# Cross-attention over 257 keys: scores made in two halves around the attend products, heads summed per batch, the output one slot later

## The chip, the cores and the metric

The kernel runs on one core of one Trainium2 chip. The time is the device time of one execution in microseconds (us), as the median of several runs.

## The reference

The program is a four-layer model over 128 batches of 32 tokens with 128 features. Layers 1 and 2 have each a cross-attention against a context of 257 keys per batch, with 16 heads of 8 features. Cut to what matters here, for one batch:

```
q = x @ Wq (+ bq)        # 32 x 128; 16 heads of 8
k = ctx @ Wk (+ bk)      # 257 x 128
v = ctx @ Wv (+ bv)      # 257 x 128
p = softmax(q k^T (+ mask)) per head   # 32 x 257
x = x + concat_heads(p @ v) @ Wo + bo
```

In layer 1 the keys and queries are also normalized, and the kernel makes the keys in a stage ahead and stores them; in layer 2 the keys are made inside and a mask over the 257 keys is added.

## The kernel before

The function `cross_attention` runs twice: as stage `l1x_att` (keys `KA` given, loaded by DMA) and as stage `l2x_att` (keys made inside, mask added). Each works through the 128 batches in slots, one for each batch, as a software pipeline: `slot(n, c, k)` does for batch n+1 the scores, for batch n the softmax factors, for n-1 the turning (transposing) of the probabilities, for n-2 the product with the values, for n+2 the keys and values. The number c = n % 4 is the place in a group of four batches, k = n // 4 the group. `run_slots4` writes the first and last slots out and runs the middle as a hardware loop over groups of four slots. The order of instructions on each engine is the order in that engine's own `slot` function; the engines meet in semaphores (`after` and `wait_ge`), and `made(n)` is the count that says that batch n is done.

TensorE, in a slot: `scores` (four products of 32 rows each, one for each quarter of the array's rows, into the four banks of `pS`; in `l2x_att` four more for the mask), `attend` (16 weight loads of 32 columns into `pO`), for c = 1 `turn_tails`, in `l2x_att` `keys`, two times four transposes in `turn`, for c = 0 `last_keys`, two value products in `values`, and for c = 1 `output` of the group before, which adds two products into the columns `X` of `pO`. float32 products take two matmul instructions and two weight loads each.

VectorE: `factors` (reciprocals of the sums), for c = 2 `add`, four `maxima`, `own_head` (the part of the attend product that belongs to each row's own head, into `own`), for c = 1 `keep_tails` and `sum_heads` (one reduction over all four batches of the group), in `l2x_att` `keys` (adds the bias and stores to `kT`), `keep_turned`.

ScalarE: four exponentials with their sums (`exponentials`, prob from pS), one copy of the turned probabilities, one copy of the values, and for c = 0 the copy of the last-key product. GpSimd: `scale` (the probabilities times their factors, 1.9 us), the tails, the masked queries of two batches ahead (`queries`), the bias for c = 0 and `last_values` for c = 1. SyncE asks for context and keys two slots ahead.

`scores` waits until all four exponentials of the batch before are done, since there is one set of four banks:

```
after(pe, p_made, n - 1)
for j in range(R):
```

## Time and profile before

| | |
|---|---|
| median of three timed runs | 3913.97 us (3908.17 to 3917.47) |
| profiled execution, its time | 3910.4 us |
| its span, first to last instruction | 3908.6 us |
| mean granted TensorE clock over the span | 0.887 |
| busy share of the span: TensorE, VectorE, ScalarE, GpSimd | 76%, 63%, 52%, 50% |
| stage `l1x_att`, first to last TensorE work | about 816 to 1281 us |
| stage `l2x_att`, first to last TensorE work | about 1836 to 2379 us |

The two stages together are about a quarter of the span. In the rows, PE is TensorE's matmuls, PEld its weight loads, DVE VectorE, ACT ScalarE, POOL GpSimd. The order of time merges instructions of one line that follow each other; xN says how many. Idle time and what ended it stand in brackets.

### The profile page before, as it was taken

What the parts mean: (1) busy time and instruction counts of PE and PEld (TensorE: products, weight loads), DVE (VectorE), ACT (ScalarE), POOL (GpSimd) and SP (SyncE); (2) the same over time, 40 slices, a digit from 0 to 9 for tenths busy, and PEclk for the clock granted to TensorE, in tenths of its full rate; (3) what the DMA queues carried; (4) which work ended last, traced back from release to release, by engine and by line L of the source; (5) the groups of instructions that cost most, each with busy time, mean ns of one, the idle gap of its engine ahead of it and who ended that gap; (6) DMA issues with size and microseconds to landing.
All of it is one profiled execution on the core that took longest, in us unless ns stands there. A gap on an engine that the chain in (4) does not pass through costs nothing. (4 is left out here: it accounts for less than half of the span.)

```text
span 3908.6 us, 79627 instructions
## 1 busy us (share of the span) xinstructions
PE 2978.2 (76%) x23619; PEld 2035.7 (52%) x23619; DVE 2481.4 (63%) x6469; ACT 2048.3 (52%) x6345; POOL 1967.2 (50%) x1964
## 2 busy tenths in 40 slices
PE   6969586778888597585999995888862558858957
PEld 4759434456666485453666663333322336735645
DVE  6856686667777573343777775989875213447862
ACT  5535405567777454233666664545431124548953
POOL 4630205667777693062565654888860441116720
PEclk9979798989999798797999998999985778978978
DMA  3300002322222000111111112434331127900000
GB/s 99 88 25 0 6 1 68 97 66 73 75 75 71 8 2 6 57 47 44 31 32 31 32 31 67 148 134 140 137 112 62 27 44 201 215 6 3 2 7 22
DMA packets 138838, 233.70 MB, mean 60 GB/s; under 512 B 28652, under 2 KB 100623, under 8 KB 137848
## 3 DMA queue, kind: packets, MB, share of 16 engines
q1 hardware_dynamic: 130488, 221.61, 19.4%
q0 software_dynamic: 8128, 9.45, 1.4%
q8 instruction: 102, 1.67, 0.2%
q14 instruction: 120, 0.98, 0.1%
HBM read 200.44 MB, written 13.71 MB: 55 GB/s over the span
## 5 line engine op out<-in xcount | busy, mean ns | idle before, releaser
L2433 POOL TENSOR_TENSOR l2x_att_prob<-l2x_att_prob,l2x_att_rs 128x1024 f32<-128x1024 f32 x128 | 242.5, 1895 | 214.1 <-DVE l2x_att_rs L2665 214.1
L3202 PE MATMUL l2a_pY<-l2a_hc,ident 128*128 128x512 f32 x512 | 273.2, 672 | 91.4 <-POOL l2a_hc L3121 57.0
L2433 POOL TENSOR_TENSOR l1x_att_prob<-l1x_att_prob,l1x_att_rs 128x1024 f32<-128x1024 f32 x128 | 242.6, 1895 | 136.8 <-DVE l1x_att_rs L2665 136.8
L3091 POOL TENSOR_TENSOR l2a_dbu<-l2a_dx,l2a_BC 128x1024 f32<-128x1024 f32 x128 | 298.6, 2354 | 20.7 <-PE l2a_pY L3202 10.6
L2622 ACT ACTIVATE l2x_att_prob<-l2x_att_pS,l2x_att_nmx 128x257 f32<-128x257 f32 x512 | 236.3, 475 | 115.4 <-DVE l2x_att_nmx L2660 115.4
L2622 ACT ACTIVATE l1x_att_prob<-l1x_att_pS,l1x_att_nmx 128x257 f32<-128x257 f32 x512 | 236.3, 475 | 102.9 <-DVE l1x_att_nmx L2660 102.8
L3219 ACT ACTIVATE l2a_pA<-l2a_dl,l2a_A 128x512 f32<-128x512 f32 x256 | 174.6, 689 | 187.7 <-DVE l2a_pH L3325 112.7
L2660 DVE TENSOR_REDUCE l2x_att_nmx<-l2x_att_pS 128x1 f32<-128x257 f32 x512 | 182.0, 418 | 110.3 <-PE l2x_att_pS L2537 110.3
L3325 DVE TENSOR_TENSOR_SCAN l2a_pH<-l2a_pA,l2a_dbu 128x512 f32<-128x512 f32 x192 | 224.8, 1217 | 23.4 <-POOL l2a_dbu L3091 12.3
L2660 DVE TENSOR_REDUCE l1x_att_nmx<-l1x_att_pS 128x1 f32<-128x257 f32 x512 | 182.0, 418 | 85.7 <-PE l1x_att_pS L2532 85.7
L3202 PEld LDWEIGHTS l2a_pY<-l2a_hc,ident 128*128 128x128 f32 x512 | 103.5, 211 | 252.6 <-issue 119.4
L1963 ACT ACTIVATE l3a_att_prob<-l3a_att_pS,l3a_att_nmx 128x128 f32<-128x128 f32 x512 | 179.6, 397 | 8.2 <-DVE l3a_att_nmx L2000 4.1
L1874 POOL TENSOR_TENSOR l3a_att_prob<-l3a_att_prob,l3a_att_rs 128x512 f32<-128x512 f32 x128 | 130.5, 1042 | 56.3 <-DVE l3a_att_rs L2021 56.3
L2207 POOL TENSOR_SCALAR l1x_KA<-l1x_k_y,l1x_k_cols 128x257 f32<-128x257 f32 x128 | 118.3, 942 | 52.7 <-DVE l1x_k_y L2329 52.7
L2548 PE MATMUL l1x_att_pT<-ident,l1x_att_prob 128*128 128x128 f32 x1024 | 140.8, 281 | 0.0
L2548 PE MATMUL l2x_att_pT<-ident,l2x_att_prob 128*128 128x128 f32 x1024 | 132.9, 273 | 0.0
L2548 PEld LDWEIGHTS l2x_att_pT<-ident,l2x_att_prob 128*128 128x128 f32 x1024 | 119.7, 141 | 13.4 <-issue 0.6
L2532 PE MATMUL l1x_att_pS<-l1x_att_kT,l1x_att_qb 32*128 32x257 f32 x1024 | 93.7, 434 | 42.8 <-ACT l1x_att_prob L2622 42.7
L248 ACT ACT_TABLE_LOAD x10 | 12.8, 1283 | 208.0 <-PEq L85 193.6
L3332 DVE TENSOR_TENSOR l2a_hc<-l2a_pH,l2a_BC 128x512 f32<-128x512 f32 x192 | 121.8, 676 | 0.0
L2548 PEld LDWEIGHTS l1x_att_pT<-ident,l1x_att_prob 128*128 128x128 f32 x1024 | 110.4, 142 | 21.1 <-issue 19.5
L1963 ACT ACTIVATION_READ_ACCUMULATOR l3a_att_prob<-l3a_att_pS,l3a_att_nmx 128x1 f32 x512 | 120.9, 236 | 0.0
(741 smaller groups left out, 8988.2 us busy)
## 6 DMA issues: line engine op xcount, KB each, us to landing
l2a_BC<-l2a_rows SPq DMA_DIRECT2D x128, 512.0 KB, 3.8
l3x_att_ctn<-ctx_n SPq DMA_DIRECT2D x32, 576.0 KB, 14.3
l0x_att_kvs<-ctx_t SPq DMA_DIRECT2D x32, 514.0 KB, 3.5
l1x_k_xin<-ctx_t SPq DMA_DIRECT2D x32, 514.0 KB, 3.5
l1x_att_ctx<-ctx_t SPq DMA_DIRECT2D x128, 128.5 KB, 2.1
l1x_att_kT<-l1x_KA SPq DMA_DIRECT2D x128, 128.5 KB, 2.2
l2x_att_ctx<-ctx_t SPq DMA_DIRECT2D x128, 128.5 KB, 2.1
l3x_att_ctx<-ctx_t SPq DMA_DIRECT2D x32, 514.0 KB, 12.5
```

Source lines behind the costliest of these rows:

```text
L1874: pool.tensor_tensor(x, x, bc(rs[:, n % 2, R * j:R * j + R], 2, P), ALU.mult).then_inc(scaled, 1)
L1963: last = act.activation(prob[:, n % 3, h, :], pS[:, j, h % R * P:(h % R + 1) * P], ACT.Exp, bias=nmx[:, n % 2, h:h + 1], accum_out=sums[:, ...
L2207: pool.tensor_scalar(parts[i].dst[:, piece(n, u)], y[:, n % 3, u, 0:width(n)], cols[i][:, 0:1], None, ALU.add).then_inc(done, 1)
L2433: pool.tensor_tensor(p, p, bc(rs[:, b, :], 2, LAST), ALU.mult).then_inc(scaled, 1)
L2548: last = pe.transpose(pT[h][:, j * P:(j + 1) * P], prob[:, b, j, h * P:(h + 1) * P], env.ident[:, :])
L2622: last = act.activation(prob[:, b, j, 0:KEYS], pS[:, j, 0:KEYS], ACT.Exp, bias=nmx[:, b, j:j + 1], accum_out=sums[:, b, j:j + 1])
L2660: dve.tensor_reduce(nmx[:, b, j:j + 1], pS[:, j, 0:KEYS], AX.X, ALU.max, negate=True).then_inc(m_made, 1)
L3091: pool.tensor_tensor(dbu[:, u % 3], dx[:, g % 2], bc(BC[:, u % RING, 0, :], 1, NC), ALU.mult).then_inc(dbu_made, 1)
L3202: last = pe.matmul(pY[c][:, :], env.ident[:, :], hc[:, u % 3, c, :], start=False, stop=n == NS - 1)
L3219: act.activation(pA[c][:, :], dl[:, g % 2, c, :], ACT.Exp, scale=A[:, c, n:n + 1]).then_inc(da_made, 1)
L3325: dve.tensor_tensor_scan(h, pA[c][:, :], dbu[:, u % 3, c, :], 0.0, ALU.mult, ALU.add).then_inc(h_made, 1)
L3332: dve.tensor_tensor(hc[:, u % 3, c, :], pH[c][:, :], BC[:, u % RING, 1, :], ALU.mult).then_inc(hc_dve, 1)
```

## The change

The four score products of a batch are made in two calls of two: rows 0 to 63 of the array at the start of the slot, rows 64 to 127 behind `attend`. Each half waits only for the two exponentials of the batch before that read the same banks, and `s_made` and `p_made` count halves. VectorE's maxima are in two pairs, with `factors` and `own_head` between them. `own` holds two batches instead of four, and `sum_heads` runs at the end of every slot over one batch. `output` moves from the end of slot c = 1 to slot c = 2, between `attend` and the second half of the scores. In `l2x_att` VectorE's `keys` stands right behind the second pair of maxima, `keep_tails` and `add` behind it. GpSimd makes the queries of two batches ahead before it scales.

```diff
@@ -2373,7 +2373,7 @@
         nmx, sums, rs = (st.sb(n, [P, 4, R]) for n in ("nmx", "sums", "rs"))
-        own = st.sb("own", [P, R, BT, S])
+        own = st.sb("own", [P, 2, R, S])
         loads = [(wv[:, :], w.wv), (wo[:, :], w.wo), (bo[:, :], w.bo.to_broadcast([P, D])),
@@ -2423,7 +2423,7 @@
                 def queries(n, b):
-                    after(pool, s_made, n - 2)
+                    after(pool, s_made, 2 * (n - 2) + 1)
                     pool.tensor_tensor(qb[:, b % 2], bc(QT[:, bass.ds(n * S, S)], 1, R), bc(env.m4[:, :], 2, S),
@@ -2446,12 +2446,12 @@
                 def slot(n, c, k):
+                    if inside(n + 2):
+                        queries(n + 2, c + 2)
                     if inside(n):
...
                             tails(c, k)
-                    if inside(n + 2):
-                        queries(n + 2, c + 2)
                     if c == 0 and inside(n):
@@ -2468,7 +2468,7 @@
                     if KA is not None:
-                        after(sp, s_made, n - 2)
+                        after(sp, s_made, 2 * (n - 2) + 1)
                     sp.dma_start(ctx[:, c % 2, 0:KEYS], env.a.ctx_t[:, bass.ds(n * KEYS, KEYS)]
@@ -2519,20 +2519,21 @@
-                def scores(n, c, k):
+                def scores(n, c, k, u):
                     b = (c + 1) % 2
-                    pe.wait_ge(q_made, made(n))
-                    if KA is None:
-                        pe.wait_ge(k_kept, made(n))
-                    else:
-                        pe.wait_ge(k_landed[b], landed_count(c, k, 1))
-                    after(pe, p_made, n - 1)
-                    for j in range(R):
+                    if u == 0:
+                        pe.wait_ge(q_made, made(n))
+                        if KA is None:
+                            pe.wait_ge(k_kept, made(n))
+                        else:
+                            pe.wait_ge(k_landed[b], landed_count(c, k, 1))
+                    after(pe, p_made, 2 * (n - 1) + u)
+                    for j in (2 * u, 2 * u + 1):
                         r = slice(32 * j, 32 * j + 32)
...
                     if masked:
-                        for j in range(R):
+                        for j in (2 * u, 2 * u + 1):
                             r = slice(32 * j, 32 * j + 32)
@@ -2554,7 +2555,7 @@
                     after(pe, own_made, n - 1)
-                    if b == 0:
+                    if b == 1:
                         after(pe, added, k - 1)
@@ -2563,7 +2564,7 @@
                 def output(g):
-                    pe.wait_ge(osum_made, made(g))
+                    pe.wait_ge(osum_made, made(4 * g + 3))
                     pe.matmul(X, osum[:, :, :].rearrange("p b q -> p (b q)"), wo[:, :], start=True, stop=False)
@@ -2572,13 +2573,17 @@
                     if inside(n + 1):
-                        scores(n + 1, c, k)
+                        scores(n + 1, c, k, 0)
                     if c == 1 and inside(n - 5):
...
                         turn_tails()
+                    if c == 2 and inside(n - 6):
+                        output(k - 1)
+                    if inside(n + 1):
+                        scores(n + 1, c, k, 1)
                     if inside(n + 2) and KA is None:
@@ -2592,9 +2597,6 @@
                         values(n + 2, c, k)
-                    if c == 1 and inside(n - 5):
-                        output(k - 1)
-
                 run_slots4(pe, slot, B, -2, 3)
@@ -2621,7 +2623,8 @@
                                               bias=nmx[:, b, j:j + 1], accum_out=sums[:, b, j:j + 1])
-                    last.then_inc(p_made, 1)
+                        if j % 2:
+                            last.then_inc(p_made, 1)
@@ -2654,19 +2657,19 @@
-                def maxima(n, b):
-                    dve.wait_ge(s_made, made(n))
-                    for j in range(R):
+                def maxima(n, b, u):
+                    dve.wait_ge(s_made, made(2 * n + u))
+                    for j in (2 * u, 2 * u + 1):
                         dve.tensor_reduce(nmx[:, b, j:j + 1], pS[:, j, 0:KEYS], AX.X, ALU.max, negate=True
...
                 def factors(n, b):
-                    dve.wait_ge(p_made, made(n))
+                    dve.wait_ge(p_made, made(2 * n + 1))
                     dve.reciprocal(rs[:, b, :], sums[:, b, :]).then_inc(rs_made, 1)
...
                     dve.wait_ge(k_made, made(n))
-                    after(dve, s_made, n - 2)
+                    after(dve, s_made, 2 * (n - 2) + 1)
                     dve.tensor_scalar(kT[:, c % 2, 0:KEYS], pKV[:, 0:KEYS], cols[:, 0:1], None, ALU.add
@@ -2676,11 +2679,9 @@
-                def sum_heads(k):
-                    dve.wait_ge(own_made, made(4 * k + 3))
-                    after(dve, out_made, k - 1)
-                    dve.tensor_reduce(osum[:, :, :].rearrange("p b q -> p (b q)"),
-                                      own[:, :, :, :].rearrange("p h b q -> p (b q) h"), AX.X, ALU.add
+                def sum_heads(n, b):
+                    dve.wait_ge(own_made, made(n))
+                    dve.tensor_reduce(osum[:, b, :], own[:, b % 2].rearrange("p h q -> p q h"), AX.X, ALU.add
                                       ).then_inc(osum_made, 1)
@@ -2693,13 +2694,13 @@
                     if b == 0:
-                        after(dve, osum_made, k - 1)
+                        after(dve, out_made, k - 1)
                     o, m = O.rearrange("p (h q) -> p h q", q=S), bc(env.m4[:, :], 2, S)
                     if KA is None:
-                        dve.scalar_tensor_tensor(out=own[:, :, b, :], in0=o, scalar=cols[:, 1:2], in1=m, op0=ALU.add,
+                        dve.scalar_tensor_tensor(out=own[:, b % 2], in0=o, scalar=cols[:, 1:2], in1=m, op0=ALU.add,
                                                  op1=ALU.mult).then_inc(own_made, 1)
                     else:
-                        dve.tensor_tensor(own[:, :, b, :], o, m, ALU.mult).then_inc(own_made, 1)
+                        dve.tensor_tensor(own[:, b % 2], o, m, ALU.mult).then_inc(own_made, 1)
@@ -2708,21 +2709,24 @@
                 def slot(n, c, k):
+                    if inside(n + 1):
+                        maxima(n + 1, (c + 1) % 4, 0)
                     if inside(n):
                         factors(n, c)
+                    if inside(n - 2):
+                        own_head(n - 2, (c - 2) % 4, k if c >= 2 else k - 1)
+                    if inside(n + 1):
+                        maxima(n + 1, (c + 1) % 4, 1)
+                    if inside(n + 2) and KA is None:
+                        keys(n + 2, c)
+                    if c == 1 and inside(n - 5):
+                        keep_tails(k - 1)
                     if c == 2 and inside(n - 6):
                         add(k - 1)
-                    if inside(n + 1):
-                        maxima(n + 1, (c + 1) % 4)
-                    if inside(n - 2):
-                        own_head(n - 2, (c - 2) % 4, k if c >= 2 else k - 1)
-                    if c == 1 and inside(n - 5):
-                        keep_tails(k - 1)
-                        sum_heads(k - 1)
-                    if inside(n + 2) and KA is None:
-                        keys(n + 2, c)
                     if inside(n - 1):
                         keep_turned(n - 1, (c - 1) % 4)
+                    if inside(n - 2):
+                        sum_heads(n - 2, (c - 2) % 4)
```

On TensorE, at the slots c = 1 (its end) and c = 2 of the loop of `l2x_att`: ahead of the change the value products (`pKV<-wv,ctx`), the output (L2567, L2570), one block of scores with its mask (`pS`), attend (`pO<-probT,v`), the keys (`pKV<-ctx,wk`) and the turns (`pT`).

```order
L2508 MATMUL l2x_att_pKV<-l2x_att_wv,l2x_att_ctx 128x128 x2
L2567 MATMUL l2x_att_pO<-l2x_att_wo,l2x_att_osum 128x128
L2570 MATMUL l2x_att_pO<-l2x_att_mt,l2x_att_pbd 128x128
L2532 MATMUL l2x_att_pS<-l2x_att_kT,l2x_att_qb 128x257 x4
L2537 MATMUL l2x_att_pS<-l2x_att_mask_b,l2x_att_sel_b 128x257 x4
L2561 MATMUL l2x_att_pO<-l2x_att_probT,l2x_att_v 32x128 x8
L2495 REGISTER_ALU
L2497 MATMUL l2x_att_pKV<-l2x_att_ctx,l2x_att_wk 128x257
L2548 MATMUL l2x_att_pT<-ident,l2x_att_prob 128x128 x8
```

The same place in the changed kernel:

```order
L2508 MATMUL l2x_att_pKV<-l2x_att_wv,l2x_att_ctx 128x128 x2
L1449 ISA
L2533 MATMUL l2x_att_pS<-l2x_att_kT,l2x_att_qb 128x257 x2
L2538 MATMUL l2x_att_pS<-l2x_att_mask_b,l2x_att_sel_b 128x257 x2
L2562 MATMUL l2x_att_pO<-l2x_att_probT,l2x_att_v 32x128 x8
L2568 MATMUL l2x_att_pO<-l2x_att_wo,l2x_att_osum 128x128
L2571 MATMUL l2x_att_pO<-l2x_att_mt,l2x_att_pbd 128x128
L1449 REGISTER_ALU
L2533 MATMUL l2x_att_pS<-l2x_att_kT,l2x_att_qb 128x257 x2
L2538 MATMUL l2x_att_pS<-l2x_att_mask_b,l2x_att_sel_b 128x257 x2
L2495 REGISTER_ALU
L2497 MATMUL l2x_att_pKV<-l2x_att_ctx,l2x_att_wk 128x257
```

The block of four score products has become two blocks of two, one on each side of attend, and the output stands between attend and the second.

On VectorE, in the same loop: ahead of the change the end of slot c = 1, with the sum over the group (`osum<-own`, 128x128), and the start of slot c = 2, with the four maxima (`nmx<-pS`) and the keys of the slot before (`kT<-pKV`).

```order
L2699 SCALAR_TENSOR_TENSOR l2x_att_own<-l2x_att_pO,l2x_att_cols,m 128x4x32
L1449 REGISTER_ALU
L2676 TENSOR_TENSOR l2x_att_pbd<-l2x_att_pO,l2x_att_batch 128x128
L2682 TENSOR_REDUCE l2x_att_osum<-l2x_att_own 128x128
L2668 REGISTER_ALU
L2670 TENSOR_SCALAR l2x_att_kT<-l2x_att_pKV,l2x_att_cols 128x257
L2687 ISA
L2689 COPY l2x_att_probT<-l2x_att_pT 128x512
L2665 RECIPROCAL l2x_att_rs<-l2x_att_sums 128x4
L2708 ISA
L2708 TENSOR_TENSOR X<-X,l2x_att_pO 128x128
L2660 TENSOR_REDUCE l2x_att_nmx<-l2x_att_pS 128x1 x4
```

Slot c = 2 of the changed kernel, whole:

```order
L2663 TENSOR_REDUCE l2x_att_nmx<-l2x_att_pS 128x1 x2
L2668 RECIPROCAL l2x_att_rs<-l2x_att_sums 128x4
L2700 SCALAR_TENSOR_TENSOR l2x_att_own<-l2x_att_pO,l2x_att_cols,m 128x128
L2661 REGISTER_ALU
L2663 TENSOR_REDUCE l2x_att_nmx<-l2x_att_pS 128x1 x2
L2671 REGISTER_ALU
L2673 TENSOR_SCALAR l2x_att_kT<-l2x_att_pKV,l2x_att_cols 128x257
L2709 ISA
L2709 TENSOR_TENSOR X<-X,l2x_att_pO 128x128
L2690 COPY l2x_att_probT<-l2x_att_pT 128x512
L2684 TENSOR_REDUCE l2x_att_osum<-l2x_att_own 128x32
```

The keys follow the second pair of maxima directly, own_head stands between the pairs, and every slot ends with a sum over one batch (128x32).

## Rows read from the trace of the kernel before

**Rows 1.** Busy time by stretch: us, busy (instructions) of each engine, granted clock, DMA.
```profile
815.00:835.00 20.00, 15.61 (x110) 10.69 (x110) 8.26 (x25) 11.77 (x41) 9.35 (x12) 0.56 0.27 81
880.00:1240.00 360.00, 310.07 (x4035) 232.96 (x4028) 279.10 (x790) 279.91 (x1047) 255.10 (x306) 1.00 0.26 75
1920.00:2340.00 420.00, 381.49 (x4598) 279.46 (x4597) 315.36 (x886) 288.28 (x1040) 252.55 (x303) 1.00 0.12 32
```

**Rows 2.** Order of time in `l1x_att`, one slot: start us, length us, what.
```profile
1006.64 0.72 PE L2532 MATMUL l1x_att_pS<-l1x_att_kT,l1x_att_qb 32*128 32x257 f32 x8 [0.46 <-ACT l1x_att_prob L2622]
...
1007.43 0.76 DVE L2660 TENSOR_REDUCE l1x_att_nmx<-l1x_att_pS 128x1 f32<-128x257 f32 x2 [0.63 <-PE l1x_att_pS L2532]
...
1007.89 0.48 ACT L2622 ACTIVATE l1x_att_prob<-l1x_att_pS,l1x_att_nmx 128x257 f32<-128x257 f32 x1 [0.54 <-DVE l1x_att_nmx L2660]
```

**Rows 3.** Order of time in `l1x_att`, TensorE's weight loads alone.
```profile
1006.64 0.31 PEld L2532 LDWEIGHTS l1x_att_pS<-l1x_att_kT,l1x_att_qb 32*128 32x128 f32 x8 [0.65 <-ACT l1x_att_prob L2622]
1007.29 0.38 PEld L2561 LDWEIGHTS l1x_att_pO<-l1x_att_probT,l1x_att_v 128*32 128x32 f32 x16 [0.33 <-issue]
1007.86 0.85 PEld L2548 LDWEIGHTS l1x_att_pT<-ident,l1x_att_prob 128*128 128x128 f32 x8 [0.20 <-issue]
1008.69 0.30 PEld L2520 LDWEIGHTS l1x_att_pKV<-l1x_att_wo,l1x_att_vm 128*128 128x128 f32 x2
1008.91 0.53 PEld L2508 LDWEIGHTS l1x_att_pKV<-l1x_att_wv,l1x_att_ctx 128*128 128x128 f32 x4
...
1011.19 0.15 PEld L2514 LDWEIGHTS l1x_att_pO<-ident,l1x_att_tail 32*32 32x32 f32 x8 [0.20 <-issue]
1011.38 0.86 PEld L2548 LDWEIGHTS l1x_att_pT<-ident,l1x_att_prob 128*128 128x128 f32 x8
...
1013.58 0.30 PEld L2567 LDWEIGHTS l1x_att_pO<-l1x_att_wo,l1x_att_osum 128*128 128x128 f32 x2 [0.85 <-DVE l1x_att_osum L2682]
...
1014.22 0.31 PEld L2532 LDWEIGHTS l1x_att_pS<-l1x_att_kT,l1x_att_qb 32*128 32x128 f32 x8
...
1020.77 0.31 PEld L2532 LDWEIGHTS l1x_att_pS<-l1x_att_kT,l1x_att_qb 32*128 32x128 f32 x8 [0.65 <-ACT l1x_att_prob L2622]
```

**Rows 4.** Order of time in `l2x_att`, TensorE's weight loads alone.
```profile
2103.97 0.31 PEld L2532 LDWEIGHTS l2x_att_pS<-l2x_att_kT,l2x_att_qb 32*128 32x128 f32 x8
...
2104.72 0.38 PEld L2561 LDWEIGHTS l2x_att_pO<-l2x_att_probT,l2x_att_v 128*32 128x32 f32 x16 [0.32 <-issue]
2105.30 0.30 PEld L2497 LDWEIGHTS l2x_att_pKV<-l2x_att_ctx,l2x_att_wk 128*128 128x128 f32 x2 [0.20 <-issue]
2105.62 1.01 PEld L2548 LDWEIGHTS l2x_att_pT<-ident,l2x_att_prob 128*128 128x128 f32 x8
2106.96 0.52 PEld L2508 LDWEIGHTS l2x_att_pKV<-l2x_att_wv,l2x_att_ctx 128*128 128x128 f32 x4 [0.33 <-DVE l2x_att_kT L2670]
2107.68 0.32 PEld L2532 LDWEIGHTS l2x_att_pS<-l2x_att_kT,l2x_att_qb 32*128 32x128 f32 x8 [0.20 <-issue]
...
2111.06 0.53 PEld L2508 LDWEIGHTS l2x_att_pKV<-l2x_att_wv,l2x_att_ctx 128*128 128x128 f32 x4
2111.71 0.31 PEld L2532 LDWEIGHTS l2x_att_pS<-l2x_att_kT,l2x_att_qb 32*128 32x128 f32 x8
...
2128.32 0.31 PEld L2532 LDWEIGHTS l2x_att_pS<-l2x_att_kT,l2x_att_qb 32*128 32x128 f32 x8
```

**Rows 5.** Order of time in `l2x_att`, VectorE alone.
```profile
2104.84 1.42 DVE L2660 TENSOR_REDUCE l2x_att_nmx<-l2x_att_pS 128x1 f32<-128x257 f32 x4 [0.89 <-PE l2x_att_pS L2537]
...
2106.43 0.48 DVE L2670 TENSOR_SCALAR l2x_att_kT<-l2x_att_pKV,l2x_att_cols 128x257 f32<-128x257 f32 x1
...
2114.37 1.05 DVE L2682 TENSOR_REDUCE l2x_att_osum<-l2x_att_own 128x128 f32<-128x512 f32 x1
```

**Rows 6.** Order of time in `l2x_att`, TensorE's matmuls alone.
```profile
2105.30 0.70 PE L2497 MATMUL l2x_att_pKV<-l2x_att_ctx,l2x_att_wk 128*128 128x257 f32 x2
2105.84 0.38 PE L2548 MATMUL l2x_att_pT<-ident,l2x_att_prob 128*128 128x128 f32 x2
```

## The prediction

> **What bounds the kernel now.** The changed function runs twice, as stage `l1x_att` (about 815 to 1281 us) and stage `l2x_att` (about 1836 to 2379 us). I read first the busy time by stretch, then in each stage the order of time of TensorE's weight loads, since a load's start says when TensorE turns to the next block, and then who was waited for.
>
> No engine is full in either stage. In 360 us of the first loop TensorE is busy 310.07 us, VectorE 279.10, ScalarE 279.91, GpSimd 255.10; in 420 us of the second 381.49, 315.36, 288.28 and 252.55 [rows 1]. In `l1x_att` the reader is to see a ring of three engines: the scores start only after ScalarE's last exponential (TensorE idle 0.46 us), VectorE's maxima start 0.79 us after the scores (0.63 idle), ScalarE's first exponential 0.46 us after that (0.54 idle) [rows 2]. A group of four batches takes 1020.77 - 1006.64 = 14.13 us [rows 3]. In `l2x_att` it takes 2128.32 - 2111.71 = 16.61 us, and there the value products also wait for the kept keys (0.33 us before L2508) [rows 4], which VectorE makes only behind all four maxima [rows 5].
>
> So waits set the pace now, but TensorE is near its own limit, and the question is what the change makes its own work come to.
>
> **TensorE's work, block by block.** From one block's first weight load to the next block's, where nothing waits, `l1x_att` shows [rows 3]: scores 7.29 - 6.64 = 0.65 us; attend 7.86 - 7.29 = 0.57; turns 8.69 - 7.86 = 0.83; the last-key product 8.91 - 8.69 = 0.22; turning of the tails 11.38 - 11.19 = 0.19; the output 14.22 - 13.58 = 0.64. Two value products up to the scores behind them are 2111.71 - 2111.06 = 0.65 [rows 4]. `l2x_att` has scores with their mask at 4.72 - 3.97 = 0.75, attend 0.58, keys 5.62 - 5.30 = 0.32; its turns' loads take 1.01, of which I take 0.98 as the way to the values. The edge of the loop costs another 0.72 - 0.65 = 0.07, from 2106.96 to 2107.68 [rows 4].
>
> **The half scores.** Four 32-row products go at the same time: their eight matmul instructions span 0.72 us [rows 2], and a single key product over all 128 rows, as wide (257 columns), in two instructions spans 0.70 [rows 6]. So four quarter-array products cost what one product costs, and two of them will cost that too: each half is 0.65 us (0.75 with mask), not half of it. The number of instructions does not change; TensorE gains one whole block in each slot. It stands between attend and the turns (or keys), so it has both a change of array layout ahead and one behind, as the present block has; that is the row I size it by. Bounds: nothing of fill and drain, which leaves the streaming, 5.84 - 5.30 = 0.54 from the key product to the turn behind it [rows 6] less 0.11 of load, = 0.43; above, 0.75 in both.
>
> The Trainium skill (TensorE: Matmul & The Clock Gate, section "Measured speedup vs the span model") measured four-row packing at 3.07 times, not 4 times: a pack of four then costs 1.30 single products, and a pack of two less. The two rows above (0.72 against 0.70) do not show that surcharge, so the row decides here. An estimate from that page, a pack of two at 1.1 of a single product, would put each half at 0.55 us and the sum on the faster side; it stands with the rival of that sign below.
>
> The output moves from behind the values to between attend and the second half, a layout change on both sides: 0.64. Its wait for the sum of heads (0.85 us in [rows 3]) goes, since the sum is made a slot earlier.
>
> **The other engines.** The four maxima, exponentials and their lengths stay; only waits are split. VectorE loses one reduction of 1.05 us in four slots [rows 5] and gets four over a quarter of the elements: between 0.26 (in proportion) and 1.05 each, I take 0.3 because the instruction is long for its elements. That is 1.2 for 1.05, hidden: VectorE's mean of a slot is 279.10 x 3.53 / 360 = 2.74 us, ScalarE's 2.74, GpSimd's 2.50; in `l2x_att` 315.36 x 4.15 / 420 = 3.12, 2.85 and 2.50 [rows 1]. All lie under TensorE's new sum. Even at 1.05 each VectorE would be at 3.5 and 3.9. GpSimd making queries first puts one product over an eighth of the scaling's elements ahead of the scaling, and the scaled probabilities are turned a slot later, behind more than 1 us of slack. The key and context loads of SyncE now wait for the second half, some 1.2 us later in the slot; they are asked for two slots ahead, so more than 2 us remain. The ring of scores, maxima and exponentials is cut: the first half of the next batch needs only two exponentials done.
>
> **The sum.** `l1x_att`: a slot is 0.65 + 0.57 + 0.65 + 0.83 + 0.65 = 3.35; four are 13.40, with 0.22 + 0.19 + 0.64 + 0.07 it is 14.52, against 14.13: +0.39 a group. With 31 groups in full stride (128 batches, less filling and emptying) +12.1 us.
>
> `l2x_att`: 0.75 + 0.58 + 0.75 + 0.32 + 0.98 + 0.65 = 4.03; four are 16.12, with the same 1.12 it is 17.24, against 16.61: +0.63 a group, +19.5 us. Here VectorE's keys come in as well. Counted from the slot's start the second half loads at 1.33; the maxima begin 0.87 behind it (3.97 to 4.84), two take half of 1.42, the keys 0.48, and the values load 0.05 behind (6.91 to 6.96) [rows 4, 5]: 3.44, where TensorE arrives at 1.33 + 0.75 + 0.32 + 0.98 = 3.38. The own-head product is now ahead of the second maxima and off this way. I add 0.05 a slot, 6.2 us; by the bounds it is 0 or, if the load ahead is lost too (0.11), 0.16 a slot, 20 us.
>
> Filling: from 815 to 835 us the granted clock is 0.56 [rows 1], mostly the 1.2 GHz level, where the added blocks cost double for about two slots: +3 us (0 to 6). Emptying: the last output waits for a sum of 0.3 instead of 1.05 us, -0.7 in each stage, -1.4.
>
> Together 12.1 + 19.5 + 6.2 + 3 - 1.4 = +39 us. The profiled execution took 3910.4 us (span 3908.6 and 1.8 around it), which gives 3950; the median of the timed runs, 3914, lies 3.6 above it, so I forecast 3953 us.
>
> **The rivals.**
> - Faster: a half is less than a block, because the layout changes cost nothing in the new place or a pack of two is less work than a pack of four. With the second half at 0.43 in `l1x_att` the group is 14.52 - 0.88 = 13.64, -0.49; in `l2x_att` 0.22 a slot less gives 16.36 without the keys' delay, -0.25: together -23 us, 3891. It decides where the added half is under 0.55 us in `l1x_att` (0.65 less 0.39 / 4). For it speaks that TensorE waits 0.46 us ahead of the scores; against it that the gap of 0.33 us ahead of attend's loads, behind scores, is there in every slot [rows 3], and the 0.70 us of a single product. The estimate from the skill's packing figure (both halves at 0.55, 0.20 less a slot) would give about -17 us, 3897. The Trainium skill (TensorEngine Tiling (Array Packing), "Key Properties") also says that a change of tiling mode drains TensorE, against the first half of this rival, and that gap agrees. Chance 0.10.
> - Even: halves at 0.58 each (0.07 less, twice a slot, 0.56 a group) make 13.96 and, with half of the keys' delay, 16.78 a group, -0.17 and +0.17, so that what the waits give back TensorE pays; within 8 us of 3914. The rows speak for it only in that nothing there shows a half by itself. Chance 0.08.
> - A new wait on top of a full TensorE: in each slot the second half waits for its semaphore or the values for the keys, with 0.1 us more in both stages (0.11 is the load ahead that is lost when a block starts from a wait): 248 slots x 0.1 = +25, 3978 us. For it speaks the closeness of 3.44 to 3.38, against it that in `l1x_att` every other engine has 0.8 us of slack. Chance 0.12.
> - The forecast, TensorE's own blocks as the pace: 0.70; its own range is 3935 to 3970.
>
> **How the numbers follow.** A measurement of this kernel tells 0.2% (8 us) from no change. The forecast and the new wait are slower: 0.82; even 0.08; faster 0.10. The range leaves out the faster and the even case and reaches to the new wait's 3978 with a little beyond: 3932 to 3982.
>
> **What would show it.** Right: in both loops TensorE's weight loads follow each other with no idle time put down to ScalarE; scores twice a slot, each 0.65 us to the next block; groups of 14.5 and 17.4 us; ScalarE and VectorE idle longer than before; the wait of L2568 for the sum gone. Wrong: a half block at 0.55 or under; groups shorter than 14.1 and 16.6; scaling or the probabilities' copies arriving late for the turns or attend; stages other than these two changing by more than 1 us.

## The result and the profile after

The changed kernel takes 3962.0 us (median of four runs, 3957 to 3973) against 3911.6 for the kernel before: the ratio is 1.0119, with a 95% interval of 1.0083 to 1.0154. It is slower by about 50 us, where 3953 us (3932 to 3982) was forecast. Timed once more, with six runs against seventeen, the ratio was 1.0114 (1.0084 to 1.0144).

The busy time by stretch of the changed kernel answers to [rows 1] (us, busy time and instructions of each engine, granted clock, DMA share, GB/s):

```profile
880.00:1240.00 360.00, 356.51 (x3879) 252.03 (x3876) 276.42 (x837) 279.38 (x1008) 245.44 (x295) 1.00 0.25 72
1920.00:2340.00 420.00, 419.98 (x4412) 304.06 (x4408) 315.78 (x920) 289.16 (x995) 242.14 (x291) 1.00 0.12 30
```

TensorE's column stood at 310.07 and 381.49; it is now 356.51 of 360 and 419.98 of 420. The other engines' columns hardly moved. Whether TensorE is also the pace of both stages, e3_twice tests below.

How that time is made up is seen in the weight loads of `l1x_att`, over the end of one group and nearly the whole of the next (start us, length us, engine, line, what; [rows 3] before):

```profile
1000.22 0.30 PEld L2568 LDWEIGHTS l1x_att_pO<-l1x_att_wo,l1x_att_osum 128*128 128x128 f32 x2 [0.20 <-issue]
...
1000.87 0.30 PEld L2533 LDWEIGHTS l1x_att_pS<-l1x_att_kT,l1x_att_qb 32*128 32x128 f32 x4
1001.50 0.86 PEld L2549 LDWEIGHTS l1x_att_pT<-ident,l1x_att_prob 128*128 128x128 f32 x8 [0.33 <-issue]
1002.32 0.53 PEld L2508 LDWEIGHTS l1x_att_pKV<-l1x_att_wv,l1x_att_ctx 128*128 128x128 f32 x4
1002.97 0.30 PEld L2533 LDWEIGHTS l1x_att_pS<-l1x_att_kT,l1x_att_qb 32*128 32x128 f32 x4
1003.65 0.41 PEld L2562 LDWEIGHTS l1x_att_pO<-l1x_att_probT,l1x_att_v 128*32 128x32 f32 x16 [0.39 <-issue]
1004.26 0.30 PEld L2533 LDWEIGHTS l1x_att_pS<-l1x_att_kT,l1x_att_qb 32*128 32x128 f32 x4 [0.20 <-issue]
...
1006.36 0.30 PEld L2533 LDWEIGHTS l1x_att_pS<-l1x_att_kT,l1x_att_qb 32*128 32x128 f32 x4
1007.16 0.38 PEld L2562 LDWEIGHTS l1x_att_pO<-l1x_att_probT,l1x_att_v 128*32 128x32 f32 x16 [0.51 <-issue]
...
1014.86 0.30 PEld L2568 LDWEIGHTS l1x_att_pO<-l1x_att_wo,l1x_att_osum 128*128 128x128 f32 x2 [0.20 <-issue]
```

The second half of the scores takes 1001.50 - 1000.87 = 0.63 us up to the turns, as long as the block of four took before (0.65). The output takes 0.65 from its first load to the half behind it. No idle time is put down to ScalarE or to the sum any more. The group is 1014.86 - 1000.22 = 14.64 us for 14.13. Attend starts later than the block of 0.63 us in three slots of four: 0.80 us behind the first half in the slot behind the loop's edge (1006.36 to 1007.16), and 0.68 (1002.97 to 1003.65) and 0.69 in two others.

In `l2x_att` ([rows 4] before) the same view shows, over one group:

```profile
2101.48 0.15 PEld L2514 LDWEIGHTS l2x_att_pO<-ident,l2x_att_tail 32*32 32x32 f32 x8 [0.20 <-issue]
...
2105.69 0.30 PEld L2568 LDWEIGHTS l2x_att_pO<-l2x_att_wo,l2x_att_osum 128*128 128x128 f32 x2 [0.20 <-issue]
...
2106.33 0.30 PEld L2533 LDWEIGHTS l2x_att_pS<-l2x_att_kT,l2x_att_qb 32*128 32x128 f32 x4
...
2107.07 0.30 PEld L2497 LDWEIGHTS l2x_att_pKV<-l2x_att_ctx,l2x_att_wk 128*128 128x128 f32 x2 [0.32 <-issue]
2107.40 1.01 PEld L2549 LDWEIGHTS l2x_att_pT<-ident,l2x_att_prob 128*128 128x128 f32 x8
2108.39 0.52 PEld L2508 LDWEIGHTS l2x_att_pKV<-l2x_att_wv,l2x_att_ctx 128*128 128x128 f32 x4
2109.03 0.30 PEld L2533 LDWEIGHTS l2x_att_pS<-l2x_att_kT,l2x_att_qb 32*128 32x128 f32 x4
...
2115.47 1.01 PEld L2549 LDWEIGHTS l2x_att_pT<-ident,l2x_att_prob 128*128 128x128 f32 x8
2116.62 0.30 PEld L2520 LDWEIGHTS l2x_att_pKV<-l2x_att_wo,l2x_att_vm 128*128 128x128 f32 x2
...
2118.80 0.15 PEld L2514 LDWEIGHTS l2x_att_pO<-ident,l2x_att_tail 32*32 32x32 f32 x8 [0.20 <-issue]
```

VectorE's keys in the slot with the output and in the one with the last-key product:

```profile
2107.86 0.48 DVE L2673 TENSOR_SCALAR l2x_att_kT<-l2x_att_pKV,l2x_att_cols 128x257 f32<-128x257 f32 x1
...
2115.93 0.48 DVE L2673 TENSOR_SCALAR l2x_att_kT<-l2x_att_pKV,l2x_att_cols 128x257 f32<-128x257 f32 x1
```

The half with its mask is 2107.07 - 2106.33 = 0.74 us. The values load 0.05 us behind the end of the keys (2108.34 to 2108.39), 0.99 us behind the turns, where 0.98 is the way without a wait: TensorE and the keys arrive together, and hardly anything is lost. In the slot with the last-key product it is 1.15 us; that product's load starts 0.21 us behind the keys (2116.41 to 2116.62). The group is 2118.80 - 2101.48 = 17.32 us.

One line that stands once in each group, the last-key product L2520, gives the time of 31 groups at a glance, in the kernel before and then in the changed one (count of loads, length in ns, first and last start in us). The last of the 31 falls into the emptying of the pipeline and is shorter (in `l1x_att` 13.25 us before and 12.92 after), so the distance is a little less than 31 times a group of the loop; as the mean over the loop a group is 14.13 and then 14.65 us in `l1x_att`, 16.62 and then 17.34 in `l2x_att`.

```profile
L2520 PEld LDWEIGHTS l1x_att_pKV<-l1x_att_wo,l1x_att_vm x64: 190/191/192, 839.2 to 1276.4; 128*128 128x128 f32 x64
L2520 PEld LDWEIGHTS l2x_att_pKV<-l2x_att_wo,l2x_att_vm x64: 186/189/192, 1861.5 to 2373.9; 128*128 128x128 f32 x64
```

```profile
L2520 PEld LDWEIGHTS l1x_att_pKV<-l1x_att_wo,l1x_att_vm x64: 190/191/192, 848.1 to 1300.5; 128*128 128x128 f32 x64
L2520 PEld LDWEIGHTS l2x_att_pKV<-l2x_att_wo,l2x_att_vm x64: 186/189/192, 1891.2 to 2425.0; 128*128 128x128 f32 x64
```

437.2 us became 452.4 (+15.2), and 512.4 became 533.8 (+21.4). With filling and emptying, from a stage's first instruction to its last, `l1x_att` went from 467.3 to 480.2 us (+12.9) and `l2x_att` from 547.2 to 571.2 (+24.0): +36.9 us, where the two traces differ by 50.6 in span. The other 13.7 us lie outside the changed stages; they are taken up behind the experiments.

### The profile page after: what moved, and what is told of

Its sections match the earlier page's. It is cut to its first block and busy times, and to the rows that moved or that the text cites. A ratio compares the mean times of both kernels' runs of the same rounds, so it can differ in the third digit from the quotient of the medians.

```text
span 3959.2 us, 80265 instructions
## 1 busy us (share of the span) xinstructions
PE 3141.5 (79%) x23619; PEld 2131.7 (54%) x23619; DVE 2508.0 (63%) x6661; ACT 2076.1 (52%) x6345; POOL 1964.2 (50%) x1964
## 5 line engine op out<-in xcount | busy, mean ns | idle before, releaser
L2663 DVE TENSOR_REDUCE l2x_att_nmx<-l2x_att_pS 128x1 f32<-128x257 f32 x512 | 193.8, 420 | 129.2 <-PE l2x_att_pS L2538 129.2
L2663 DVE TENSOR_REDUCE l1x_att_nmx<-l1x_att_pS 128x1 f32<-128x257 f32 x512 | 193.8, 420 | 106.3 <-PE l1x_att_pS L2533 106.3
L3329 DVE TENSOR_TENSOR_SCAN l2a_pH<-l2a_pA,l2a_dbu 128x512 f32<-128x512 f32 x192 | 224.8, 1216 | 23.4 <-POOL l2a_dbu L3095 12.2
L2533 PE MATMUL l1x_att_pS<-l1x_att_kT,l1x_att_qb 32*128 32x257 f32 x1024 | 180.7, 434 | 0.6 <-ACT l1x_att_prob L2624 0.6
L2533 PE MATMUL l2x_att_pS<-l2x_att_kT,l2x_att_qb 32*128 32x257 f32 x1024 | 179.4, 434 | 0.0
L2549 PEld LDWEIGHTS l2x_att_pT<-ident,l2x_att_prob 128*128 128x128 f32 x1024 | 120.5, 142 | 13.7 <-issue 0.9
```

The costliest lines, as they stand in the source:

```text
L2533: last = pe.matmul(pS[:, j, 0:KEYS], qb[r, b].rearrange("p h q -> p (h q)"), kT[r, b, 0:KEYS], start=True, stop=not masked)
L2549: last = pe.transpose(pT[h][:, j * P:(j + 1) * P], prob[:, b, j, h * P:(h + 1) * P], env.ident[:, :])
L2663: dve.tensor_reduce(nmx[:, b, j:j + 1], pS[:, j, 0:KEYS], AX.X, ALU.max, negate=True).then_inc(m_made, 1)
L3329: dve.tensor_tensor_scan(h, pA[c][:, :], dbu[:, u % 3, c, :], 0.0, ALU.mult, ALU.add).then_inc(h_made, 1)
```

## Experiments

In the table the medians stand against the kernel before on the same chip; 31 groups is the distance from the first to the last L2520 load. That kernel's median was 3911.6 us beside the first run of the changed one, 3923.3 beside e1 to e4, and 3918.0 beside the other three.

| kernel | median us | ratio (95%) | 31 groups l1x, l2x, us |
|---|---|---|---|
| before | | | 437.2, 512.4 |
| changed | 3962.0 | 1.0119 (1.0083 to 1.0154) | 452.4, 533.8 |
| changed, again | 3966.5 | 1.0114 (1.0084 to 1.0144) | 452.6, 534.0 |
| e1_whole | 3826.0 | 0.9752 (0.9731 to 0.9773) | 407.8, 443.2 |
| e2_adjacent | 3802.8 | 0.9687 (0.9664 to 0.9710) | 386.2, 443.4 |
| e3_twice | 4076.9 | 1.0399 (1.0370 to 1.0429) | 505.2, 586.4 |
| e4_split_alone | 4003.2 | 1.0191 (1.0164 to 1.0219) | 471.7, 550.3 |
| e5_queries_first | 3916.2 | 0.9995 (0.9978 to 1.0011) | 437.3, 512.1 |
| e7_whole_own_first | 3861.6 | 0.9841 (0.9814 to 0.9868) | 407.8, 470.2 |

**Whole scores, with the rest of the change (e1_whole).** From the kernel before, with `own`, `sum_heads` and the output as in the change, and VectorE's keys forward; GpSimd keeps its order of before:

```diff
                     if c == 1 and inside(n - 5):
                         turn_tails()
+                    if c == 2 and inside(n - 6):
+                        output(k - 1)
...
                     if inside(n):
                         factors(n, c)
-                    if c == 2 and inside(n - 6):
-                        add(k - 1)
                     if inside(n + 1):
                         maxima(n + 1, (c + 1) % 4)
+                    if inside(n + 2) and KA is None:
+                        keys(n + 2, c)
                     if inside(n - 2):
                         own_head(n - 2, (c - 2) % 4, k if c >= 2 else k - 1)
...
-                        sum_heads(k - 1)
-                    if inside(n + 2) and KA is None:
-                        keys(n + 2, c)
+                    if c == 2 and inside(n - 6):
+                        add(k - 1)
...
+                    if inside(n - 2):
+                        sum_heads(n - 2, (c - 2) % 4)
```

> Against the kernel before: the scores stay one block of four (as before), and only the rest of the change is made: heads summed per batch into a buffer of two batches, the output in slot c = 2 behind attend, VectorE's keys directly behind the four maxima, own_head behind them. GpSimd's order is that of before. Theory (the second block of scores fills TensorE and costs all that the rest gives back): TensorE's own work is 2.70 us a slot in l1x_att and 3.28 in l2x_att plus 0.28 a slot for tails, last keys, output and loop edge, so the ring of scores, maxima and exponentials paces l1x_att at about 3.25 us a slot (group 13.0 to 13.3 for 14.13), and TensorE with the keys' wait paces l2x_att at 3.5 to 3.7 (group 14.2 to 14.8 for 16.61). Together 26 to 35 us plus 56 to 75 us saved: 3805 to 3835 us. Rival (the sum per batch or the moved output costs the time, not the halves): no faster than the kernel before, 3910 to 3950 us.

It takes 3826 us, 2.5% less than the kernel before. In the loops the group of `l1x_att` is 13.18 us, of `l2x_att` 14.37. So all the rest of the change is a gain of about 100 us, and the halves turn it into a loss. In `l1x_att` the ring of [rows 2] is still there, as the rows of its weight loads show:

```profile
1006.97 0.53 PEld L2508 LDWEIGHTS l1x_att_pKV<-l1x_att_wv,l1x_att_ctx 128*128 128x128 f32 x4
1008.15 0.31 PEld L2532 LDWEIGHTS l1x_att_pS<-l1x_att_kT,l1x_att_qb 32*128 32x128 f32 x8 [0.65 <-ACT l1x_att_prob L2622]
1008.79 0.38 PEld L2561 LDWEIGHTS l1x_att_pO<-l1x_att_probT,l1x_att_v 128*32 128x32 f32 x16 [0.33 <-issue]
```

**The halves next to each other (e2_adjacent).** From the changed kernel:

```diff
                     if inside(n + 1):
                         scores(n + 1, c, k, 0)
+                        scores(n + 1, c, k, 1)
...
                         output(k - 1)
-                    if inside(n + 1):
-                        scores(n + 1, c, k, 1)
...
-                    if inside(n + 1):
-                        maxima(n + 1, (c + 1) % 4, 0)
                     if inside(n):
                         factors(n, c)
-                    if inside(n - 2):
-                        own_head(n - 2, (c - 2) % 4, k if c >= 2 else k - 1)
                     if inside(n + 1):
+                        maxima(n + 1, (c + 1) % 4, 0)
                         maxima(n + 1, (c + 1) % 4, 1)
                     if inside(n + 2) and KA is None:
                         keys(n + 2, c)
+                    if inside(n - 2):
+                        own_head(n - 2, (c - 2) % 4, k if c >= 2 else k - 1)
```

> The changed kernel, but the second half of the scores stands directly behind the first, ahead of attend, each half still waiting for its own two exponentials; VectorE makes factors, then both pairs of maxima, the keys, own_head. Theory (a half is as long as a whole because the quarters of the array not used stay empty, and two halves share one block if nothing stands between them and the second need not wait): TensorE's slot falls back to about 3.0 us in l1x_att and 3.56 in l2x_att, the ring is no longer than ScalarE's 2.74 us, so groups of 12.0 to 13.0 and 14.2 to 14.8 us, 3775 to 3825 us. If the second half comes up while the first is done (its exponentials late), two blocks stay: groups of 13.5 to 14.5 in l1x_att. Rival (two semaphore counts and more instructions in each slot cost the time wherever the halves stand): near the changed kernel, 3940 to 3965 us.

It takes 3803 us, the best of all versions, 3.1% under the kernel before. Its weight loads in `l1x_att` show both cases that the expectation named:

```profile
1001.74 0.31 PEld L2533 LDWEIGHTS l1x_att_pS<-l1x_att_kT,l1x_att_qb 32*128 32x128 f32 x8
1002.38 0.38 PEld L2562 LDWEIGHTS l1x_att_pO<-l1x_att_probT,l1x_att_v 128*32 128x32 f32 x16 [0.33 <-issue]
...
1004.62 0.61 PEld L2533 LDWEIGHTS l1x_att_pS<-l1x_att_kT,l1x_att_qb 32*128 32x128 f32 x8
1005.57 0.38 PEld L2562 LDWEIGHTS l1x_att_pO<-l1x_att_probT,l1x_att_v 128*32 128x32 f32 x16 [0.33 <-issue]
...
1010.79 0.30 PEld L2533 LDWEIGHTS l1x_att_pS<-l1x_att_kT,l1x_att_qb 32*128 32x128 f32 x4
1011.30 0.30 PEld L2533 LDWEIGHTS l1x_att_pS<-l1x_att_kT,l1x_att_qb 32*128 32x128 f32 x4 [0.21 <-ACT l1x_att_prob L2623]
1011.96 0.38 PEld L2562 LDWEIGHTS l1x_att_pO<-l1x_att_probT,l1x_att_v 128*32 128x32 f32 x16 [0.36 <-issue]
```

Where the second half's exponentials are ready, both halves together take 1002.38 - 1001.74 = 0.64 us, one block: they run on different rows of the array at the same time. Where they come a little late it is 0.95, and where TensorE waits for them in between it is 1.17, two blocks less a little overlap. The ring is cut as in the changed kernel, for 0 to 0.53 us a slot instead of 0.63. The groups are 12.48 and 14.38 us, against 14.65 and 17.34 in the changed kernel: 0.54 us a slot less in `l1x_att`, and in `l2x_att` 0.74, the whole block.

**The second half made twice (e3_twice).** The cost by itself:

```diff
-                    for j in (2 * u, 2 * u + 1):
-                        r = slice(32 * j, 32 * j + 32)
-                        last = pe.matmul(pS[:, j, 0:KEYS], qb[r, b].rearrange("p h q -> p (h q)"), kT[r, b, 0:KEYS],
-                                         start=True, stop=not masked)
+                    for again in range(1 + u):
+                        for j in (2 * u, 2 * u + 1):
+                            r = slice(32 * j, 32 * j + 32)
+                            last = pe.matmul(pS[:, j, 0:KEYS], qb[r, b].rearrange("p h q -> p (h q)"),
+                                             kT[r, b, 0:KEYS], start=True, stop=not masked or again < u)
```

> The changed kernel, but the float32 products of the second half of the scores are made twice into the same banks (the first making is overwritten), directly behind each other, with no change of array layout between: 0.43 us more streaming on TensorE in each of 256 slots. Theory (TensorE is the pace in both stages): all of it appears, 0.43 x 4 = 1.7 us a group, +105 to +120 us against the changed kernel, about 4070 to 4080 us. Rival (another engine or a wait is the pace and TensorE has slack): under +60 us.

```profile
1001.57 0.73 PEld L2534 LDWEIGHTS l1x_att_pS<-l1x_att_kT,l1x_att_qb 32*128 32x128 f32 x8
1002.63 0.86 PEld L2550 LDWEIGHTS l1x_att_pT<-ident,l1x_att_prob 128*128 128x128 f32 x8 [0.33 <-issue]
```

The half, made twice, is 1.06 us instead of 0.63: 0.43 us more. The 31 groups grew against the changed kernel by 52.8 and 52.6 us, 0.43 us for each of 124 slots (0.43 x 124 = 53.3): nearly all of the added TensorE work comes out at the end, as it must where TensorE is the pace. The added products also come ahead of the exponentials of their half, so a chain through the other engines would grow alike; against it stand the rows of the changed kernel, where TensorE's blocks follow each other with at most 0.17 us lost in a slot. The busy column alone would not have shown the pace. Here is that of e2_adjacent in `l1x_att`, just as full, though TensorE waits there for ScalarE (the 0.21 us above):

```profile
880.00:1220.00 340.00, 339.98 (x4302) 261.16 (x4300) 298.51 (x928) 303.47 (x1118) 271.50 (x325) 1.00 0.28 83
```

**The split alone (e4_split_alone).** From the changed kernel, with the sums, the buffer `own` and the output of the kernel before, and `add` at the start of VectorE's slot:

```diff
-                    if c == 2 and inside(n - 6):
-                        output(k - 1)
...
                     if inside(n + 2):
                         values(n + 2, c, k)
+                    if c == 1 and inside(n - 5):
+                        output(k - 1)
...
+                    if c == 2 and inside(n - 6):
+                        add(k - 1)
                     if inside(n + 1):
                         maxima(n + 1, (c + 1) % 4, 0)
...
                     if c == 1 and inside(n - 5):
                         keep_tails(k - 1)
+                        sum_heads(k - 1)
```

> Against the kernel before: only the split. The scores in two halves around attend with maxima in two pairs, factors and own_head between them, keys behind the second pair, and GpSimd's queries first; heads summed once a group with four batches in the buffer, output at the end of slot c = 1, as before. Theory: the second block fills TensorE; the output adds 0.45 behind the values in place of 0.64, but the sum of 1.05 us is waited for there and stands ahead of the copy of the turned probabilities: groups of 14.3 to 15.0 in l1x_att and 17.2 to 18.0 in l2x_att, 3945 to 3985 us. Rival (the loss comes from the moved output and the sums): 3880 to 3915 us, at or under the kernel before.

It is slower than expected, 4003 us: the groups are 15.27 and 17.86 us, the first above the 15.0 that I gave. The rows that make it, here and then in the kernel before (the output behind it is in [rows 3]):

```profile
1006.57 0.53 PEld L2508 LDWEIGHTS l1x_att_pKV<-l1x_att_wv,l1x_att_ctx 128*128 128x128 f32 x4
1007.85 0.30 PEld L2568 LDWEIGHTS l1x_att_pO<-l1x_att_wo,l1x_att_osum 128*128 128x128 f32 x2 [0.75 <-DVE l1x_att_osum L2686]
```

```profile
1012.21 0.53 PEld L2508 LDWEIGHTS l1x_att_pKV<-l1x_att_wv,l1x_att_ctx 128*128 128x128 f32 x4
```

From the values to the output it takes 1007.85 - 1006.57 = 1.28 us here, where the values take 0.65 in the changed kernel: 0.63 us more, and that is the whole difference of the groups (15.27 for 14.65). Before the change the same way took 1013.58 - 1012.21 = 1.37 us. So this wait is not new, and before the change no slack took it up either, as far as e1_whole tells, where it is gone and the group of `l1x_att` is 0.95 us shorter than before. Over the two stages, from their first to their last instruction, the sums per batch, the output's new place and `add`'s are worth 38 us with the halves apart (1089.4 to 1051.4), and with whole scores the rest of the change is worth 100 us (1014.5 to 914.9).

**GpSimd's order alone (e5_queries_first).** From the kernel before:

```diff
+                    if inside(n + 2):
+                        queries(n + 2, c + 2)
                     if inside(n):
                         scale(n, c)
                         if c >= 2:
                             tails(c, k)
-                    if inside(n + 2):
-                        queries(n + 2, c + 2)
```

> Against the kernel before: only GpSimd's order, the queries of two batches ahead before the scaling. Theory (GpSimd waits in every slot and its results are used a slot later): no effect, within 8 us of the kernel before, groups of 14.1 and 16.6 us. Rival (GpSimd's order is part of the loss, because the scaling ends later or the queries wait for the second half): 10 us or more slower.

No effect: 0.9995 (0.9978 to 1.0011), and the same groups to 0.3 us in 31.

**Whole scores, own_head ahead of the keys (e7_whole_own_first).** From e1_whole:

```diff
-                    if inside(n + 2) and KA is None:
-                        keys(n + 2, c)
                     if inside(n - 2):
                         own_head(n - 2, (c - 2) % 4, k if c >= 2 else k - 1)
                     if c == 1 and inside(n - 5):
                         keep_tails(k - 1)
+                    if inside(n + 2) and KA is None:
+                        keys(n + 2, c)
```

> As the version with whole scores and sums per batch, but VectorE keeps the order of before in a slot: own_head and keep_tails ahead of the keys. Theory (the sums per batch and the moved output carry the gain; the order of the keys matters only in l2x_att, where the values wait for them): l1x_att as there (13.2 us a group), l2x_att later by at most 0.34 us a slot, groups of 14.4 to 15.6, so 3825 to 3870 us. Rival (the order of the keys carries the gain of l2x_att): group of 16 us or more, 3875 to 3900 us.

`l1x_att` is the same as in e1_whole, and `l2x_att` takes 27.0 us more in 31 groups, 0.22 us a slot. Sums per batch and the moved output give 29.4 us in `l1x_att` and 42.2 in `l2x_att` (from 437.2 and 512.4); having the keys first gives the other 27.

**The changed kernel again (again_after).**

> The changed kernel itself, against the kernel before on the same chip: how much of the measured difference lies outside the two stages. Theory (the two stages are 12.9 and 24.0 us longer; the other 14 us of the two traces come from where the granted clock happened to rise in the stages between): the ratio is 1.009 to 1.012, and in this trace the time outside the two stages lies nearer to that of before. Rival (the change costs something outside the two stages, as code that is loaded later): the time outside the two stages is again 10 us or more above that of before.

The 31 groups repeat to 0.2 us. The time outside the two stages doesn't: of this trace's 3968.7 us span 1052.5 are in the two stages, and 2916.2 outside, against 2907.8 in the first trace and 2894.1 in that of the kernel before. So my expectation that it would come nearer to before failed, and what the rival named, 10 us or more above before, is there again. The medians say the same: 3966.5 - 3918.0 = 48.5 us, of which the two stages take 38.0. What these stretches show is the granted clock. The same two stretches of the kernel before, then of the changed one in its first trace and in this one, all ahead of the first changed stage:

```profile
459.00:500.00 41.00, 21.41 (x132) 16.96 (x133) 20.44 (x101) 13.84 (x30) 6.82 (x8) 0.65 0.05 14
500.00:600.00 100.00, 79.33 (x198) 30.62 (x196) 86.66 (x357) 3.96 (x9) 2.50 (x3) 0.93 0.02 3
```

```profile
459.00:500.00 41.00, 25.39 (x119) 22.04 (x120) 18.63 (x98) 13.15 (x29) 6.81 (x8) 0.50 0.05 14
500.00:600.00 100.00, 85.89 (x203) 32.53 (x201) 78.64 (x290) 0.80 (x2) 0.00 (x0) 0.93 0.00 1
```

```profile
459.00:500.00 41.00, 22.65 (x134) 17.19 (x134) 20.09 (x100) 13.80 (x30) 6.80 (x8) 0.67 0.05 14
500.00:600.00 100.00, 80.64 (x188) 30.75 (x188) 84.28 (x336) 2.92 (x6) 1.22 (x2) 0.91 0.01 3
```

In the first stretch the clock was at its upper level for a while in the trace of the kernel before (0.65) and never in the first of the changed kernel (0.50, that is 1.2 GHz). The changed stages come only later, so the work here is the same, and it is not bound to the kernel: the second trace of the changed one reads 0.67, and the part with the first router's norm takes 38.8 us in it for 45.1. Over the nine traces that part took 38.5 to 38.8 us in three and 41.6 to 45.2 in six, and the expert part behind it 91.2 or 95.1 to 96.8; the trace of the kernel before has the short one each time. These two parts make 12.2 of the 50.6 us between the two traces. Outside the two stages e5_queries_first stands at 2896.1 us, near the kernel before, and all the other versions at 2907.8 to 2920.8; whether that is chance stays open.

## Why the prediction was right

Measured 3962 against 3953 forecast, and the trace gives the terms of the sum one by one.

- **A half costs a whole block.** Sized 0.65 and 0.75 us, measured 0.63 and 0.74. Shown by the rows, and by the adjacent halves, which share one block of 0.64. The faster and the even rival, which needed 0.55 and 0.58, fall with it, and so does the estimate of 0.55 from the packing figure.
- **TensorE becomes the pace.** Busy 356.51 of 360 and 419.98 of 420 us; shown by the half made twice together with the rows of blocks.
- **The group of `l1x_att`.** Forecast 14.52, measured 14.65. The loop's edge was sized at 0.07 and costs 0.80 - 0.63 = 0.17 here, and attend starts some 0.05 late in two other slots. The forecast gave every other engine 0.8 us of slack; that is slack in busy time, and the way through the engines is tighter. In those two slots ScalarE's copy of the turned probabilities ends 0.07 us before attend loads:

```profile
1002.99 0.59 ACT L2632 ACTIVATE l1x_att_probT<-l1x_att_pT 128x512 f32<-128x512 f32 x1
```

  That this copy holds attend is not shown: in e4_split_alone one of the slots has the same 0.69 us though the copy ended 1.35 us ahead (1007.83 to 1009.18). The trace puts the gap to issue alone, so its cause is open. In 31 groups +15.2 us for +12.1.
- **The group of `l2x_att`.** Forecast 17.24 and 0.20 for the keys, measured 17.34. The keys take what was forecast, but elsewhere: 0.01 in three slots and 0.17 in the one with the last-key product (0.99 and 1.15 for 0.98), where 0.05 was put on each. The 0.10 too much lies in the blocks with their mask (0.74 for 0.75, eight times) and in the loop's edge (0.03 for 0.07). In 31 groups +21.4 us for 19.5 + 6.2 = 25.7; the rest of that gap is mostly the last of the 31, which became 0.10 us shorter where it was counted as 0.8 longer.
- **Filling and emptying.** Forecast +3 and -1.4, together +1.6; measured 12.9 + 24.0 - 15.2 - 21.4 = +0.3. The single sum was taken at 0.3 us and has a median of 0.365, hidden as said.
- **The order of GpSimd costs nothing.** Shown by itself.
- **A new wait on a full TensorE.** Not in the changed kernel beyond the 0.1 to 0.2 us a group above, but e4_split_alone shows what it would be: 0.63 us a group, paid in full.
- **The sum.** +39 us forecast in the two stages, +36.9 measured, and +38.0 in the second trace. That it is so close is in part luck: the misses of +3.1, -4.3 and -1.3 us above nearly cancel. That the stages elsewhere would change by less than 1 us was wrong: they differ by 13.7 us between the two traces, in steps of 3 to 7 us with the granted clock, and this is what lies between the 3950 us forecast for the profiled execution and its 3961. The sum had no term for it; the width of the range covered it.

What the prediction did not look for is that the rest of the change is worth 100 us when the second block is not paid. It could have been read from the same rows: TensorE's blocks without the second half add up to 4 x 2.70 + 1.12 = 11.9 us a group in `l1x_att` and 4 x 3.28 + 1.12 = 14.2 in `l2x_att`, and 12.48 and 14.38 were reached.

## What to carry to other kernels

Here products on half of the array's rows cost the time of products on all of them (0.63 and 0.65 us), unless their partners ran beside them: to split a packed block in order to cut a wait, put the pieces directly behind each other, so that they run as one where their inputs are ready. Before a wait is removed, add up the blocks of the engine that waits, from load to load; where that sum, with what the change adds, comes out above the period, it becomes the period, however many waits are removed. Here it was 11.9 us in a period of 14.13, and 14.5 with four blocks of 0.65 more. When a change has several parts, run the version without the part that adds work: here it was the difference between 1.2% slower and 2.5% faster, or 3.1% with the halves side by side.

## What was not expected of the hardware

Two packed halves whose second has a wait of its own still ran as one block of 0.64 us when that wait was met in time. A reduction of 128 elements in four-element sums took 0.365 us where 512 took 1.05, so 0.26 in proportion and some 0.1 on top (count, then shortest, median and longest in ns):

```profile
L2684 DVE TENSOR_REDUCE l1x_att_osum<-l1x_att_own x128: 356/365/374, 841.8 to 1302.8; 128x32 f32<-128x128 f32 x128
```

Short stages far from the change differed by 3 to 7 us from trace to trace (38.5 or 45.1 us for one of them), with the granted clock at 0.65 or 0.50 in the stretch of that one.
